# A layer norm whose 1/sqrt moves from ScalarE and VectorE to GpSimd, with its steps placed anew

## What was changed

VectorE now makes mean and variance alone (no quarter of the variance, no reciprocals, no refinement, no shift). GpSimd adds eps and raises to the power of -0.5 (one tensor_scalar and one tensor_tensor for a group of graphs). VectorE writes the outputs of all graphs, where ScalarE wrote those of graphs 0 to 6. ScalarE has no root and no first wait for a table of constants. The places of the steps are new; in the tail both of GpSimd's last powers (places 97 and 104) stand ahead of its last two stores (104 and 105). In the fallback the old arithmetic stays.

```diff
@@ -141,11 +141,10 @@
 
 NORMS = [(0, 1), (2, 3), (4, 5), (6,), (7,)]
 NORM_AT = dict(
-    dve_stats=[45, 71, 89, 94, 101],
-    act_root=[52, 78, 92, 99, 104],
-    dve_rstd=[53, 83, 89, 99, 106],
-    out=[57, 86, 92, 102, 107],
-    pool_store=[60, 90, 98, 99, 104],
+    dve_stats=[48, 70, 89, 96, 98],
+    pool_rstd=[51, 77, 87, 97, 104],
+    out=[58, 85, 92, 100, 107],
+    pool_store=[57, 90, 92, 104, 105],
 )
 
 LAST_SUMS_AT = 98
...
@@ -723,26 +722,11 @@
                     last = nc.scalar.activation(rowb2[:, l, all_of, :], PA[:, 0:columns], ACT.Identity, scale=b2col[:, l:l + 1])
                 last.then_inc(read["PA"], 1)
 
-            def out_step(c):
-                act.wait_ge(shift_ok, c + 1)
-                for g in NORMS[c]:
-                    nc.scalar.activation(outs[:, g, :], y[:, g, :], ACT.Identity, scale=rstd[:, g:g + 1], bias=shift[:, g:g + 1])\
-                        .then_inc(outs_ok, 1)
-
-            def root_step(c):
-                act.wait_ge(quarter_ok, c + 1)
-                a, b = NORMS[c][0], NORMS[c][-1] + 1
-                nc.scalar.activation(root[:, a:b], quarter[:, a:b], ACT.Sqrt).then_inc(root_ok, 1)
-
             def prepare(n):
                 for c in due("act_xT", n): prepared("PA", "xT", c, xT)
                 for c in due("act_adj1", n): prepared("PB", "adj1", c, adj1)
                 for c in due("act_adj2", n): prepared("PB", "adj2", c, adjw[:, :, 0, :])
                 for c in due("act_rowsum", n): rowsum_copy(c)
-                for c in norms_due("act_root", n): root_step(c)
-                for c in norms_due("out", n):
-                    if c < len(NORMS) - 1:
-                        out_step(c)
 
             def unit(n):
                 k, q = divmod(n, QUADS)
@@ -762,21 +746,12 @@
                         taken("PM", ("y", g), y[:, g, :])
                 prepare(2 * n + 1)
 
-            act.wait_ge(order_in, 16)
-
-            nc.scalar.activation(root[:, 0:1], iota[:, 0:1], ACT.Sqrt).then_inc(table_ok, 1)
-            act.wait_ge(table_ok, 1)
             for n in range(BEFORE, UNITS):
                 unit(n)
-            for n in TAIL:
-                for c in norms_due("act_root", n): root_step(c)
-                for c in norms_due("out", n):
-                    if c < len(NORMS) - 1:
-                        out_step(c)
 
             with act.If(overflow(act) > 0):
                 for b in range(GRAPHS):
-                    act.wait_ge(quarter_ok, len(NORMS) + b + 1)
+                    act.wait_ge(quarter_ok, b + 1)
                     nc.scalar.activation(root[:, 0:1], quarter[:, 0:1], ACT.Sqrt).then_inc(root_ok, 1)
 
 
@@ -835,6 +810,15 @@
                 pool.wait_ge(base_ok, LAYERS * (GROUP_OF[g] + 1))
                 P.tensor_tensor(hsum[:, g, :], hT[:, g, :], base[1][:, g, :], ALU.add).then_inc(hsum_ok, 1)
 
+            def rstd_step(c):
+
+                pool.wait_ge(stats_ok, c + 1)
+                a, b = NORMS[c][0], NORMS[c][-1] + 1
+                P.tensor_scalar(quarter[:, a:b], meanvar[:, a:b, 1], EPS, None, ALU.add).then_inc(eps_ok, 1)
+                pool.wait_ge(eps_ok, c + 1)
+                pool.wait_ge(power_ok, 1)
+                P.tensor_tensor(rstd[:, a:b], quarter[:, a:b], power[:, a:b], ALU.pow).then_inc(rstd_ok, 1)
+
             def store(c):
 
                 pool.wait_ge(outs_ok, NORMS[c][-1] + 1)
@@ -846,6 +830,7 @@
             def prepare(n):
                 for c in due("pool_adj", n): adj_step(c)
                 for c in due("pool_base", n): base_step(c)
+                for c in norms_due("pool_rstd", n): rstd_step(c)
                 for c in norms_due("pool_store", n): store(c)
 
             def unit(n):
@@ -986,29 +972,12 @@
             def row_stats(g):
                 return V.bn_stats(stats[:, g, :], rows(g))
 
-            def norm_stats(graphs, last):
+            def norm_aggregate(graphs, last):
 
                 norm_then(last)
                 for g in graphs:
                     last = V.bn_aggr(meanvar[:, g, :], stats[:, g, :])
-                norm_then(last)
-                a, b = graphs[0], graphs[-1] + 1
-                V.tensor_scalar(quarter[:, a:b], meanvar[:, a:b, 1], 0.25, 0.25 * EPS, ALU.mult, ALU.add).then_inc(quarter_ok, 1)
-
-            def norm_rstd(graphs, c):
-
-                dve.wait_ge(root_ok, c + 1)
-                a, b = graphs[0], graphs[-1] + 1
-                norm_then(V.reciprocal(inv[:, a:b], root[:, a:b]))
-                for g in graphs:
-                    one = slice(g, g + 1)
-                    last = V.tensor_scalar(refined[:, one], quarter[:, one], inv[:, one], root[:, one], ALU.mult, ALU.add)
-                norm_then(last)
-                norm_then(V.reciprocal(rstd[:, a:b], refined[:, a:b]))
-                if c < len(NORMS) - 1:
-                    for g in graphs:
-                        last = V.tensor_scalar(shift[:, g:g + 1], meanvar[:, g, 0:1], rstd[:, g:g + 1], -1.0, ALU.mult, ALU.mult)
-                    last.then_inc(shift_ok, 1)
+                return last
 
             def norm_out(g, done):
                 V.tensor_scalar(outs[:, g, :], rows(g), meanvar[:, g, 0:1], rstd[:, g:g + 1], ALU.subtract, ALU.mult)\
@@ -1019,11 +988,11 @@
                     for g in NORMS[c]:
                         dve.wait_ge(written["PM"] if g == GRAPHS - 1 else read["PM"], number("PM", ("y", g)))
                         last = row_stats(g)
-                    norm_stats(NORMS[c], last)
-                elif step == "dve_rstd":
-                    norm_rstd(NORMS[c], c)
+                    norm_aggregate(NORMS[c], last).then_inc(stats_ok, 1)
                 else:
-                    norm_out(NORMS[c][0], outs_ok)
+                    dve.wait_ge(rstd_ok, c + 1)
+                    for g in NORMS[c]:
+                        norm_out(g, outs_ok)
 
             def prepare(n):
                 for c in due("dve_nzT", n): nzT_step(c)
@@ -1034,10 +1003,9 @@
                     for g in due(f"dve_take{i}", n): take_step(g, i)
                 for c in due("dve_index", n): index_copy(c)
                 for g in due("dve_W", n): W_step(g)
-                for step in ("dve_stats", "dve_rstd", "out"):
+                for step in ("dve_stats", "out"):
                     for c in norms_due(step, n):
-                        if step != "out" or c == len(NORMS) - 1:
-                            norm_step(step, c)
+                        norm_step(step, c)
 
             def unit(n):
                 k, q = divmod(n, QUADS)
@@ -1063,6 +1031,7 @@
                 V.tensor_scalar(some[:, :], overs[:, :], 1.0, None, ALU.min).then_inc(some_ok, 1)
 
             V.memset(warm[:, :], 0.0).then_inc(warm_ok, 1)
+            V.memset(power[:, :], -0.5).then_inc(power_ok, 1)
             V.memset(onesrow[:, :], 1.0).then_inc(ones_ok, 1)
             for n in range(BEFORE, UNITS):
                 unit(n)
```

More of the change, by code:

```diff
@@ L259, in gnn_kernel @@
         meanvar = sb("meanvar", [128, GRAPHS, 2])
-        quarter, root, inv, refined, rstd, shift = [sb(n, [128, GRAPHS]) for n in "quarter root inv refined rstd shift".split()]
+        quarter, root, inv, refined, rstd, power = [sb(n, [128, GRAPHS]) for n in "quarter root inv refined rstd power".split()]
         outs = sb("outs", [128, GRAPHS, D])
@@ L286, in gnn_kernel @@
         uv_done, z_done, sum_done, count_done = [sem(f"pe_{s}") for s in "uv z sum count".split()]
-        uvhi_ok, uvmid_ok, root_ok, table_ok = [sem(f"act_{s}") for s in "uvhi uvmid root table".split()]
+        uvhi_ok, uvmid_ok, root_ok = [sem(f"act_{s}") for s in "uvhi uvmid root".split()]
         m_ok = [sem(f"act_m{q}") for q in range(QUADS)]
         (nzT_ok, perm_ok, nz_ok, take_ok, uvrest_ok, ones_ok, warm_ok, last_mlo_ok, sT_ok,
-         norm_ok, quarter_ok, shift_ok, outs_ok, overs_ok, some_ok,
+         norm_ok, quarter_ok, stats_ok, power_ok, outs_ok, overs_ok, some_ok,
          flag_ok) = [sem(f"dve_{s}") for s in (
-            "nzT perm nz take uvrest ones warm last_mlo sT norm quarter shift outs overs some flag".split())]
+            "nzT perm nz take uvrest ones warm last_mlo sT norm quarter stats power outs overs some flag".split())]
         mrest_ok = [sem(f"dve_mrest{q}") for q in range(SPLIT_QUADS)]
         mlo_ok = [sem(f"pool_mlo{q}") for q in range(SPLIT_QUADS)]
-        b1_ok, uvlo_ok, hsum_ok, adjw_ok, base_ok = [sem(f"pool_{s}") for s in "b1 uvlo hsum adjw base".split()]
+        b1_ok, uvlo_ok, hsum_ok, adjw_ok, base_ok, eps_ok, rstd_ok = [sem(f"pool_{s}") for s in "b1 uvlo hsum adjw base eps rstd".split()]
         adjg = sb("adjg", [128, STEP, NODES])
@@ L1117, in general @@
                 dve.wait_ge(g_y_ok, b + 1)
-                norm_stats((0,), row_stats(0))
-                norm_rstd((0,), len(NORMS) + b)
+                norm_then(norm_aggregate((0,), row_stats(0)))
```

(5 more changed lines are left out.)

## The computation

```python
for l in range(2):
    ai = einsum('bnd,od->bno', h, w1[l][:, :d])
    aj = einsum('bnd,od->bno', h, w1[l][:, d:])
    m = relu(ai[:, :, None, :] + aj[:, None, :, :] + b1[l])
    m = einsum('bijd,od->bijo', m, w2[l]) + b2[l]
    h = h + (m * adj[..., None]).sum(axis=2)
y = x + h
out = (y - mean(y)) / sqrt(var(y) + 1e-05)      # over the last axis
```

## Where the time went without the edit

| | before |
|---|---|
| median of 3 runs | 115.19 us (114.9 to 115.25) |
| the profiled execution, its own time | 115.49 us |
| its span, slowest core (core 2) | 113.6 us |
| spans of the 8 cores | 108.6 to 113.6 us |
| busy: TensorE / VectorE / GpSimd / ScalarE | 97.6 / 80.1 / 68.9 / 50.5 us |
| mean granted TensorE clock of core 2 | 0.978 |

### Its profile

The page is one execution under the profiler, slowest core; times in us unless marked ns, Lnnn a source line. Parts: engine busy times, 40 slices in busy tenths (PEclk is TensorE's granted clock), DMA queues, the critical chain, the costliest instruction groups (busy, mean ns, idle before and its releaser), DMA issues.

```text
span 113.6 us, 4092 instructions; the slowest of 8 cores (108.6 to 113.6 us)
## 1 busy us (share of the span) xinstructions
PE 97.6 (86%) x1573; PEld 90.0 (79%) x1573; DVE 80.1 (71%) x293; ACT 50.5 (44%) x121; POOL 68.9 (61%) x90
## 2 busy tenths in 40 slices
PE   6759985987898999999999999998999998996600
PEld 6648755976797999988999999897899997994500
DVE  0133396599969999999857989696558748567940
ACT  4012124356055636554275566462734565636110
POOL 0018505974733949587359675998685559385372
PEclk9999999999999999999999999999999999999965
DMA  4699544010111011101111101112111101111021
GB/s 68 116 279 239 189 101 106 17 35 14 35 35 32 12 45 27 29 6 26 26 26 44 37 18 40 35 39 58 42 40 35 35 14 36 39 35 46 6 65 39
DMA packets 14502, 6.15 MB, mean 54 GB/s; under 512 B 11146, under 2 KB 13838, under 8 KB 14478
## 3 DMA queue, kind: packets, MB, share of 16 engines
q1 hardware_dynamic: 14222, 5.31, 19.6%
q0 software_dynamic: 256, 0.52, 1.5%
HBM read 3.05 MB, written 0.52 MB: 31 GB/s over the span
## 4 chain that ended last, share of the span: by engine, by line
PE 46%; DVE 18%; POOL 11%; issue 10%; DMA 5%; ACT 4%; POOLq 1%; SPq 1%; DVEq 0%
PE Z L578 15%; DVE take L925 6%; POOL mlo L814 5%; PE Z L583 5%; PE PS L554 5%; PE PU L522 4%; DVE mrest L954 4%; PE PS L540 4%; POOL out_dram L843 4%; DMA CF<-in_tables_f_dram 3%; PE Z L429 3%; DVE junk L888 2%; DMA ustack<-parts 2%; ACT m L695 1%; PE PA L505 1%
## 5 line engine op out<-in xcount | busy, mean ns | idle before, releaser
L578 PE MATMUL Z<-parts,take 128*128 128x128 bf16 x528 | 48.6, 218 | 2.2 <-issue 1.7
L578 PEld LDWEIGHTS Z<-parts,take 128*128 128x128 bf16 x528 | 38.4, 102 | 3.9 <-issue 3.4
L814 POOL TENSOR_TENSOR mlo<-mrest 128x512 bf16<-128x512 f32 x31 | 32.1, 1042 | 14.5 <-DVE mrest L954 14.2
L695 ACT ACTIVATE m<-Z 128x512 f32<-128x512 f32 (+1 forms) x48 | 26.8, 561 | 26.4 <-PE Z L583 20.6
L583 PE MATMUL Z<-ustack,CB 99*128 99x128 bf16 x165 | 36.4, 220 | 0.5 <-issue 0.3
L954 DVE SCALAR_TENSOR_TENSOR mrest<-Z,m 128x512 f32<-128x512 f32 x32 | 21.8, 683 | 4.7 <-ACT m L695 4.5
L808 POOL TENSOR_TENSOR parts<-uvrest,parts 128x256 bf16<-128x256 f32 x16 | 11.1, 695 | 15.0 <-ACT parts L681 15.0
L925 DVE TENSOR_TENSOR take<-rank,CB 128x112 bf16<-128x112 bf16 (+9 forms) x88 | 20.0, 292 | 0.1
L540 PE MATMUL PS<-W,m 128*128 128x20 f32 (+1 forms) x96 | 16.4, 249 | 0.1
L583 PEld LDWEIGHTS Z<-ustack,CB 99*128 99x128 bf16 x165 | 15.9, 96 | 0.0
L540 PEld LDWEIGHTS PS<-W,m 128*128 128x128 f32 x96 | 14.8, 191 | 0.6 <-issue 0.2
(11 more groups left out here) (94 smaller groups left out, 157.5 us busy)
## 6 DMA issues: line engine op xcount, KB each, us to landing
ustack<-parts SPq DMA_DIRECT2D x90, 24.0 KB, 1.9
CB<-in_tables_bf_dram SPq DMA_DIRECT2D x3, 352.0 KB, 6.1
adj_in<-in_adj_turned_dram SPq DMA_DIRECT2D x2, 128.0 KB, 3.8
x_in<-in_x_dram SPq DMA_DIRECT2D x2, 128.0 KB, 4.9
w1T<-in_w_turned_dram SPq DMA_DIRECT2D x1, 256.0 KB, 5.0
adj_in<-in_adj_turned_dram SPq DMA_DIRECT2D x1, 256.0 KB, 3.3
x_in<-in_x_dram SPq DMA_DIRECT2D x1, 256.0 KB, 4.5
CF<-in_tables_f_dram SPq DMA_DIRECT2D x1, 187.0 KB, 5.8
```

What stands on the lines that cost most here:

```text
L578: mm(o, take[:, g, 128 * t:128 * t + 128], parts[:, s, p, D:2 * D], start=(p == 0), stop=False)
L695: nc.scalar.activation(m[:, k % 2, tiles, :], Z[q][:, 0:tiles.stop - tiles.start, :], ACT.Relu).then_inc(m_ok[q], 1)
L814: P.tensor_tensor(mlo[:, k % 2, tiles, :], rest, top(rest), ALU.subtract).then_inc(mlo_ok[q], 1)
```

## A guess before measuring

TensorE was taken to bound mid-kernel, GpSimd's stores to set the end. Two stores leave the tail (2.5 us), the last power gives nearly all back, leaving about 0.2 us; the rest is small: 114.9 us, range 114.2 to 115.7.

## Timing with the edit

Slower: a run takes 3.2% more time than it did.

| | before | after |
|---|---|---|
| median | 115.05 us (114.89 to 115.25, 4 runs) | 119.31 us (118.03 to 120.53, 4 runs) |
| the profiled execution, its own time | 115.49 us | 118.03 us |
| its span, slowest core | 113.6 us (core 2) | 116.2 us (core 6) |
| spans of the 8 cores | 108.6 to 113.6 us | 112.4 to 116.2 us |

The change makes the kernel slower: ratio 1.0325, 95% interval 1.0235 to 1.0414. Ratios here leave out executions in which one die was disturbed (after, these are the two slower ones, 119.86 and 120.53 us); where too few were left for an interval, only medians are given.

What follows compares the result with a forecast made beforehand.

Steps and rivals of the forecast that it cites:

- The price of the power: GpSimd's tail, 128x1: estimated 0.25 us for a short operation, 0.6 us for eps and power with handovers.
- Pairs counted once: Only the last eps and power, in GpSimd's tail, were put on the path to the end, at 0.6 us.
- The mlo product "still fits": Before the last sums: GpSimd's product slips from 103.13 to about 103.6, ends near 104.7; TensorE loads weights at 105.04.
- The tail: Kernel end: power ends near 108.8, first remaining store starts 108.95, last 110.2, about 0.2 us earlier than 110.46.
- VectorE's outputs at 0.41 us: VectorE takes seven outputs of about 0.41 us, giving up about as much in reciprocals, refinement and shift.
- the rest is small: Outside the tail: ScalarE loses outputs and roots, VectorE's work about balances, GpSimd's mlo product slips but fits.
- The way to slower: GpSimd's power costs about 1 us, last store near 111.0, mlo late, kernel 115.9 us; chance of slower 0.22.

## Afterwards

### Why the prediction was wrong

The main cause is the time that eps and power take in GpSimd's queue, ahead of products and stores that TensorE and the end wait for. The change took 119.31 us against 115.05; the changed kernel without them, the root back on ScalarE and the reciprocals on VectorE, took 117.17 us against 115.96. Inside the traces, from ScalarE's relu of unit 30 to the start of the last store, the mean of the 8 cores is 33.3 us in the kernel before, 36.3 with the change and 34.4 with the change without eps and power: they make some 1.9 of its 3.0 us. The kernel before with these GpSimd operations added and their result unused took 119.93 us against 115.96, ratio 1.039 (1.025 to 1.053); the whole change had 1.033. That overstates them: behind the last sums this run loses 1.9 us, the change 0.6.

A second cause is that VectorE's outputs wait behind GpSimd's products: the kernel before with only the outputs moved took 117.32 us against 115.96, ratio 1.022 (1.011 to 1.034), and 34.4 us in the same stretch, 1.1 more than before. This interval overlaps with that of the change (1.024 to 1.041), so that the powers are the larger part rests on the traces' stretches and the mean spans, not on the times of the slowest core.

The prediction was 114.9 us, within 114.2 to 115.7; measured were 119.3. Its steps:

- **The price of the power.** Estimated from the adds were 0.6 us for both operations with handovers. The trace shows 0.21 to 0.25 for eps and 0.57 (one column) to 0.74 (two columns) for the power: about 0.9 to 1.05 us for a pair, half as much again or more. A wide add was the wrong neighbour for a power.
- **Pairs counted once.** Only the last pair was put on the path. There are five, and the queue has little slack. The one of graphs 2 and 3 makes TensorE stand 0.3 to 0.5 us ahead of turn 13's first sums on every core, where it had no gap; without the powers that is gone. The one of graphs 0 and 1 delays two mlo products so that both outputs of VectorE stand beside them: from the relu of unit 30 to that of unit 33 cores 4 to 7 took 6.3 to 6.5 us, before 4.4. With only the outputs moved it was 5.3, with only the unused powers added 4.4 to 4.7, with the change without powers 4.4 to 4.5; so it takes both. This is the largest single loss of the cores among which the slowest now is. That TensorE bounds mid-kernel was no reason to leave these pairs out: it does so only while nothing that it needs comes late.
- **The mlo product "still fits".** GpSimd's last product was to end near 104.7, some 0.3 us ahead of need (by the 0.6 us that it gave a pair, near 104.8). On the core that matches the one read, it ended at 105.48 and TensorE waited 0.8 us (0.7 to 0.9 on cores 0 to 3). On cores 4 to 7, which had lost time earlier, it did fit. Moving that pair behind the product took this wait away, but pushed stores back, and the kernel still took 118.18 us against 116.29. The need had moved too: the last relu came at 103.67 us (before 104.20), most likely as VectorE was free of reciprocals, so the product was wanted sooner.
- **The tail.** The first store was to follow a power that ends at 108.8. But the stores moved ahead of the wait, now behind that later product, kept GpSimd until 108.13; then two pairs ran in a row, to 109.92. The last store started at 111.47, not 110.2. That the last mean and variance come no earlier was right (108.48, before 108.16).
- **VectorE's outputs at 0.41 us.** That row was of an input in PSUM. From SBUF they take 0.34 us, and 0.98 to 1.25 us while GpSimd runs a product. VectorE's next operation behind them (uvrest) came at 75.36 us, against 73.66 on a core of the kernel before that stood 0.2 us behind it until then. So "the rest is small" failed as well: 1.5 us of mean core span when tried alone.
- **The clock** wasn't thought of. On cores 4 to 7 it fell to 1.2 GHz before the last sums were done (at 103.5 to 106.2 us, after idle time of TensorE), and the slowest core needed 3.6 us from its last relu to the reduction of the sums instead of 2.2. Some 0.6 us of that are in the matmuls at the lower clock (2.0 us for the last sums, before 1.4); 0.8 us stand behind the last of them without a cause in the rows. On cores 0 to 3 the clock fell only behind the sums, though TensorE had waited there too, so what made it fall isn't shown.
- **The way to slower.** It was named, a power of about 1 us with a late mlo product, but priced at 115.9 us: one pair's delay, without the other pairs, the outputs and the clock.

What stays open: outputs and powers don't add up (1.5 and 4.0 us of mean span alone, 2.4 to 3.2 together in the change). Three reasons show in the traces: they delay the same work, the added pairs met four stores in the tail, and the outputs of graphs 4 and 5 held up sT when moved alone but not in the change. So their shares in the change are known only roughly. On the slowest core two waits have no cause in the rows: 1.1 us of TensorE ahead of the message before the last sums, and the 0.8 us behind them. Taking outputs back to ScalarE in the changed kernel won nothing (119.56 us against 116.29), but that edit made VectorE stand 4.0 us for GpSimd's power, so it says nothing of the outputs.

### What to carry to other kernels

Price a move to GpSimd by its whole queue: for each piece, look at what stands behind it and who waits for that, at every place and not only at the end; here a microsecond for two numbers per partition was dearer than the root, reciprocals and refinement on two engines that had time. An operation of VectorE with its data in SBUF has two prices, alone and beside GpSimd (0.34 and over 1.0 us); look for a product of GpSimd at its new place. To find which part of a change costs, add it alone to the old kernel with its result unused, and take it alone out of the new one: the first showed that it costs, the second how much of the change it is. Compare stage by stage, since each of the two runs also made a wait of its own.

### What the runs showed of the hardware

- GpSimd: an add of a constant on 128x1 or 128x2 took 0.21 to 0.26 us, a power 0.57 to 0.58 us on 128x1 and 0.71 to 0.74 us on 128x2.
- VectorE's subtract of two SBUF inputs (mlo, 128x512) took 0.69 us alone and 1.91 us with GpSimd's beside it; it started first (104.14 against 104.43 us) and still lost. The Trainium skill ("SBUF — State Buffer", Who interferes with whom) has VectorE's instructions with two SBUF inputs contend with GpSimd's reads; the 1.91 us agree with it. It also has the order of issue decide who is held up, which these two starts don't bear out.
- A store that GpSimd issues took 0.96 to 1.09 us in the tail and 1.25 us beside that subtract; in mid-kernel, while VectorE made take (bf16, 128x112), up to 1.23 us in the kernel before. It did not hold up VectorE's outputs (0.34 us each beside the store at 102.11 us).
